# One AND over packed code bytes instead of four strided ones, in a decoder layer with 4-bit weights

## The chip, the cores and the metric

The kernel runs on one core of a Trainium2 chip. The metric is the device time of one execution in microseconds (us).

## What is computed

One decoder layer in float32 on 2048 tokens (8 sequences of 256) with 512 features: attention with 32 query heads and 8 key/value heads of 128, a sliding window of 64 positions, then a residual and a layer norm, then a gated feed-forward network whose weights are 4-bit codes with a scale for each block of 64, then a residual and a layer norm.

```python
def dequant_nf4(q, absmax, shape):
    w = NF4_CODE[q.reshape(-1)]
    w = w.reshape(-1, BLOCK) * absmax[:, None]
    return w.reshape(shape)
...
x = _layernorm(x + _L0_attn_ref(x, wq, wk, wv, wo), axis=-1)
x = _layernorm(x + _L0_ffn_ref(x, gate_q, gate_absmax, up_q, up_absmax, down_q, down_absmax), axis=-1)
```

## The kernel before

Every float32 matmul is made of three passes over operands that are split into a rounded high part (HI, copied by ScalarE) and a low part (LO, the rest, subtracted by VectorE in `low`, L682). These parts live in `x_parts` and in slices of one tile, `rounded`; so "rounded" in a row can be weights, queries, keys or probabilities.

The program has two stages. The attention stage has 64 steps, one for each pair of a group (8, with 4 query heads, one key and one value head) and a sequence (8). A step treats two of them at once: the `front` pair gets its projections (TensorE, L386), scores (L455, L457), the mask and row maxima (VectorE, L756, L764, L769) and exponentials (ScalarE, L588); the `back` pair, one behind, gets its probabilities turned (L415), its context (L436) and its output projection (L466). Softmax works on two halves c = 0, 1: ScalarE's exponentials give `row_sum`, VectorE inverts it (L775, `row_inv`), and GpSimd multiplies the probabilities by it (L336). In the last step of a group (`w_next`) the weights of the next group are split on the way: ScalarE copies three units of `w_raw` ahead of its exponentials (`split_w`, L631), and VectorE subtracts unit 0 behind the maxima and units 1 and 2 behind the bit planes. TensorE's projection of the next step waits for unit 1 with `w_lo`. In that next step (`first_of`) GpSimd splits the group's output weights (L348, L350) once its two multiplies are done.

Each step of the attention stage also decodes one chunk of the network's weights, 336 codes in each of 128 partitions. SyncE loads the chunk into `code_sb` as int32 (the code is the low byte of each word) and reloads it when `bits_ready` is raised. `take_bits` (VectorE) makes four planes `code_bits[:, bit, :]`, which hold code AND 1, 2, 4 and 8. `pair_values` (ScalarE, L605) makes eight candidates out of plane 0, and `merge` (VectorE, L689, three levels) picks one of them with planes 1 to 3 as masks. GpSimd scales and splits the result (L326 to L330), and SyncE parks it in HBM. The feed-forward stage reads it from there after the attention stage.

The order on every engine is the order of the code; engines wait for one another on semaphores only. On VectorE, `take_bits` stands between the two inversions in a usual step, and behind both in the `w_next` step:

```python
for c in range(2):
    dve.wait_ge(exp_done, front * 2 + c + 1)
    nc.vector.reciprocal(row_inv[:, c, :], row_sum[:, c, :]).then_inc(inv_ready, 1)
    if c == 0 and w_next is None and not ending:
        take_bits(front)
...
if w_next is not None:
    take_bits(front)
    split_w(w_next, 1)
    split_w(w_next, 2)
```

Of the kernel before, what the change touches and what calls it, by code (L numbers as in the profile page):

```python
# [24 lines left out]
ALU = mybir.AluOpType  # L25
ACT = mybir.ActivationFunctionType

P = 128
# [28 lines left out]
def decoder_layer(nc, x, xT, w_qkv, w_o, codes, absmax, masks, identity, out):  # L57
# [10 lines left out]
    CHUNKS, _, CW = codes.shape  # L68
# [9 lines left out]
    with ctx:  # L78
        def sb(name, shape, dt=F32):
            return ctx.enter_context(nc.sbuf_tensor(name, shape, dt))  # L80

        def sem(name):
            return ctx.enter_context(nc.semaphore(name))
# [47 lines left out]
        eps_sb = sb("eps_sb", [P, 1])  # L131
        ones = sb("ones", [P, 1])
        code_sb = sb("code_sb", [P, CW], mybir.dt.int32)
        code_bits = sb("code_bits", [P, 4, CW], mybir.dt.uint8)
        absmax_sb = sb("absmax_sb", [P, CW])
        pair_value = sb("pair_value", [P, 8, CW])
# [19 lines left out]
        codes_loaded, absmax_loaded = sem("codes_loaded"), sem("absmax_loaded")  # L156
# [23 lines left out]
        q_lo, k_lo, v_lo = sem("q_lo"), sem("k_lo"), sem("v_lo")  # L180
        masked = sem("masked")
        max_found, neg_max_ready, inv_ready = sem("max_found"), sem("neg_max_ready"), sem("inv_ready")
        bits_ready, merged = sem("bits_ready"), sem("merged")
        pt_lo, o_lo, y_added = sem("pt_lo"), sem("o_lo"), sem("y_added")
        eps_set, stats_done, var_done, rstd_done, x1_normed, x1_lo = (
            sem("eps_set"), sem("stats_done"), sem("var_done"), sem("rstd_done"), sem("x1_normed"),
# [344 lines left out]
        def _(act):  # L531
            def copy(dst, src):
                return nc.scalar.activation(dst, src, ACT.Copy)  # L533
# [6 lines left out]
            def step(front, b, back, back_b, back_g, w_next=None, first_of=None, last=False, ending=False):  # L540
                if front is not None:
                    for c in range(2):
                        act.wait_ge(q_done, front * 2 + c + 1)
                        copy(q_parts[:, HI, c, :, :].rearrange("p j (h q) -> p j h q", h=2),
                             PROJ[c][:, :].rearrange("p (h j q) -> p j h q", h=2, j=NB)).then_inc(q_hi, 1)
                if front is None:
                    for t in (0, 1):
                        split_x1(t)
                elif back is None:
                    for b_ in range(2, EARLY):  # L550
                        round_x(b_)
                if back is not None:
                    for bp in range(2):
                        act.wait_ge(probs_turned, back * 2 + bp + 1)
                        copy(pt_parts[:, HI, bp, :], TURN[bp]).then_inc(pt_hi, 1)
                if ending:
                    std(0)
                if front is None:
                    split_x1(2)
                if front is not None:  # L560
                    act.wait_ge(kv_done, front + 1)
                    copy(vT[:, :], PROJ[0][:, N:2 * N]).then_inc(vT_copied, 1)
                    copy(k_parts[:, HI, :], PROJ[0][:, 0:N]).then_inc(k_hi, 1)
                    if ending:

                        assert 2 * GC <= at[1]
                        act.wait_ge(kv_done, G * B)
                        act.wait_ge(parked_sem, 16 * -(-GC // CW))
                        load_ffn(0, 0)
                if back is not None:  # L570
                    for bp in range(2):
                        act.wait_ge(ctx_done, back * 2 + bp + 1)
                        copy(o_parts[:, HI, :, bp * P:(bp + 1) * P].rearrange("p h (k q) -> p k h q", k=2),
                             CTX[bp][:, :].rearrange("p (k h q) -> p k h q", k=2, h=HQ)).then_inc(o_hi, 1)
                if front is not None:
                    act.wait_ge(v_turned, front + 1)
                    copy(v_parts[:, HI, :, :].rearrange("p w d -> p (w d)"), PROJ[1][:, 0:3 * P]).then_inc(v_hi, 1)
                    if back is None:
                        for b_ in range(EARLY, LATE):
                            round_x(b_)  # L580
                    if w_next is not None:
                        act.wait_ge(kv_done, front + 1)
                        split_w(w_next)
                    for c in range(2):
                        act.wait_ge(neg_max_ready, front * 2 + c + 1)
                        for j in range(NB):
                            at_ = probs[:, c, j * P:(j + 1) * P]
                            e = nc.scalar.activation(at_, at_, ACT.Exp, bias=neg_max[:, c, j:j + 1], scale=SCALE,  # L588
                                                     accum_out=row_sum[:, c, j:j + 1])
                        e.then_inc(exp_done, 1)  # L590
                    if not ending:
                        pair_values(front)
                if front is None:
                    split_x1(3)
                    std(1)
                    pair_values(CHUNKS - 1)

            def pair_values(f):

# [28 lines left out]
            def split_w(g, first_unit=0):  # L628
                for u in range(first_unit, 3):
                    act.wait_ge(w_loaded[u], g * 16 + 16)  # L630
                    copy(w_parts[:, HI, u, :, :], w_raw[:, u, :].rearrange("p (k c) -> p k c", k=KT)).then_inc(w_hi, 1)  # L631
# [47 lines left out]
        def _(dve):  # L679
            def low(dst, src, hi):  # L680

                return nc.vector.tensor_tensor(dst, src, f32(hi), ALU.subtract)  # L682
# [11 lines left out]

            def take_bits(f):

                codes_u8 = code_sb[:, :].bitcast(mybir.dt.uint8).rearrange("p (c e) -> p c e", e=4)[:, :, 0]
                if not isinstance(f, int) or f > 0:
                    dve.wait_ge(merged, f * 3)
                dve.wait_ge(codes_loaded, f * 16 + 16)  # L700
                for bit in range(4):
                    i = nc.vector.tensor_scalar(code_bits[:, bit, :], codes_u8, 1 << bit, None, ALU.bitwise_and)  # L702
                i.then_inc(bits_ready, 1)

            def step(front, b, back, back_b, back_g, w_next=None, first_of=None, last=False, ending=False):
                if ending:
# [157 lines left out]

            nc.vector.memset(row_max[:, :, :], 0.0).then_inc(y_added, 2)
            nc.vector.memset(ones[:, :], 1.0).then_inc(ones_set, 1)
            for half in range(2):
                ks = slice(half * HALF, half * HALF + HALF)
                dve.wait_ge(x0_hi, half + 1)
                low(x_parts[:, LO, ks, 0:N], x_raw[:, 0, ks, :], x_parts[:, HI, ks, 0:N]).then_inc(x0_lo, 1)  # L870
                dve.wait_ge(w_hi if half else w_half_hi, 1)
                low(w_parts[:, LO, 0, ks, :],
                    w_raw[:, 0, half * UW // 2:(half + 1) * UW // 2].rearrange("p (k c) -> p k c", k=HALF),
                    w_parts[:, HI, 0, ks, :]).then_inc(w_lo if half else w_half_lo, 1)
# [129 lines left out]
```

## Time and profile before

| | |
|---|---|
| three executions | 1704.85, 1706.8 and 1707.34 us (median 1706.8) |
| span of the profiled execution, first to last instruction | 1703.5 us |
| what the median has beside that span | 3.3 us |
| TensorE busy (matmul / weight load) | 1663.3 / 1507.8 us |
| VectorE, ScalarE, GpSimd busy | 1166.4, 801.0, 416.0 us |
| mean granted TensorE clock | 0.995 of full speed |

Times in rows count from the span's start. The profiled execution's own time isn't listed apart from the three; its span is what sums are made against. Busy shares are means over both stages: the attention stage ends at about 1231 us, and all of the decoding work lies in it. PE is TensorE's matmuls, PEld its weight loads, DVE is VectorE, ACT ScalarE, POOL GpSimd.

### The profile page before, as it was taken

The page shows a single profiled execution, that of the slowest core. Times are in us where ns is not written, and L with a number is a line of the kernel's source. Part 1 is how long each engine was busy: PE and PEld are TensorE (multiplying, and loading weights), DVE is VectorE, ACT ScalarE, POOL GpSimd, SP SyncE. Part 2 cuts the span into 40 slices and gives each one's busy share as a digit, 9 for nine tenths or more (in the row PEclk, how much of TensorE's full clock was granted, in tenths as well). Part 3 has the DMA queues.
Part 4 walks back from the last instruction along what each step waited for, and adds up shares of the span by engine and source line. Part 5 has one row for each costly group of instructions (what it writes and reads, how often), then busy time and mean ns, then how long its engine had stood idle before and what let it go on. Part 6 is the DMA issues. An engine that isn't in the chain of part 4 may idle for free.

```text
span 1703.5 us, 31506 instructions
## 1 busy us (share of the span) xinstructions
PE 1663.3 (98%) x10528; PEld 1507.8 (89%) x10528; DVE 1166.4 (68%) x2869; ACT 801.0 (47%) x2288; POOL 416.0 (24%) x352
## 2 busy tenths in 40 slices
PE   6999999999999999999999999999999999999997
PEld 5899999999999999999999999899888888888886
DVE  7777877887787787778778777888953323323246
ACT  4556555655655565565556556555631111111112
POOL 5322422332242224225222422422200000000002
PEclk8999999999999999999999999999999999999999
DMA  6411211121112112111211211111220110110102
GB/s 205 169 44 35 80 49 44 36 94 32 44 56 74 36 45 94 32 44 38 93 32 44 98 32 32 45 36 32 103 82 5 70 74 0 74 74 0 74 0 99
DMA packets 52280, 100.27 MB, mean 59 GB/s; under 512 B 5024, under 2 KB 42016, under 8 KB 49440
## 3 DMA queue, kind: packets, MB, share of 16 engines
q1 hardware_dynamic: 50352, 77.94, 14.3%
q10 hardware_dynamic: 1904, 22.02, 3.3%
q8 instruction: 14, 0.23, 0.1%
q14 instruction: 10, 0.08, 0.0%
HBM read 73.73 MB, written 26.21 MB: 59 GB/s over the span
## 4 chain that ended last, share of the span: by engine, by line
PE 87%; DVE 8%; ACT 2%; issue 1%; DMA 1%; DVEq 0%; POOL 0%; SPq 0%; ACTq 0%; POOLq 0%
PE proj L386 29%; PE ctx L466 18%; PE middle L503 9%; PE proj L503 9%; PE middle L455 4%; PE middle L523 4%; PE ctx L523 4%; PE ctx L436 4%; PE middle L415 3%; DVE rounded L682 2%; DVE pair_value L689 2%; PE middle L457 2%; DVE probs L764 1%; PE proj L446 1%; DVE code_bits L702 1%
## 5 line engine op out<-in xcount | busy, mean ns | idle before, releaser
L386 PE MATMUL proj<-x_parts,rounded 128*128 (+1 forms) x4608 | 582.5, 285 | 11.7 <-DVE rounded L682 11.7
L386 PEld LDWEIGHTS proj<-x_parts,rounded 128*128 128x128 f32 x4608 | 567.5, 192 | 18.7 <-DVE rounded L682 7.4
L466 PE MATMUL ctx<-rounded 128*128 128x512 f32 x1536 | 364.7, 393 | 1.5 <-DVE rounded L682 1.5
L466 PEld LDWEIGHTS ctx<-rounded 128*128 128x128 f32 x1536 | 283.5, 188 | 59.5 <-issue 1.8
L682 DVE TENSOR_TENSOR rounded<-proj,rounded 128x512 fp32r<-128x512 f32 (+2 forms) x256 | 150.6, 589 | 208.5 <-ACT rounded L533 207.3
L588 ACT ACTIVATE probs<-probs,neg_max 128x128 f32<-128x128 f32 x512 | 199.6, 391 | 191.6 <-DVE neg_max L769 191.6
L689 DVE COPY_PREDICATED pair_value<-code_bits,pair_value 128x1344 f32<-128x1344 uint8 (+2 forms) x192 | 223.1, 1162 | 0.1
L605 ACT ACTIVATE pair_value<-code_bits 128x336 f32<-128x336 uint8 x512 | 198.3, 470 | 42.8 <-DVE code_bits L702 40.2
L326 POOL TENSOR_TENSOR pair_value<-pair_value,absmax_sb 128x336 f32<-128x336 f32 x64 | 58.1, 908 | 603.1 <-DVE pair_value L689 603.1
L336 POOL TENSOR_TENSOR probs<-probs,row_inv 128x512 f32<-128x512 f32 x128 | 139.1, 1089 | 223.3 <-DVE row_inv L775 223.3
L533 ACT ACTIVATE rounded<-proj 128x512 fp32r<-128x512 f32 (+2 forms) x256 | 130.1, 509 | 121.1 <-PE proj L386 120.7
L503 PE MATMUL middle<-x_parts,rounded 128*128 128x512 f32 x672 | 157.3, 389 | 0.0
L503 PE MATMUL proj<-x_parts,rounded 128*128 128x512 f32 x672 | 157.1, 389 | 0.0
L503 PEld LDWEIGHTS proj<-x_parts,rounded 128*128 128x128 f32 x672 | 126.1, 188 | 26.1
L503 PEld LDWEIGHTS middle<-x_parts,rounded 128*128 128x128 f32 x672 | 126.0, 188 | 26.1
L455 PE MATMUL middle<-rounded 128*128 128x256 f32 x512 | 128.8, 342 | 14.0 <-DVE rounded L682 14.0
L764 DVE CUSTOM_DVE_ANT_0 probs<-middle,probs 128x128 f32<-128x128 f32 x512 | 118.6, 287 | 18.5 <-DVE probs L756 0.2
L702 DVE TENSOR_SCALAR code_bits<-code_sb 128x336 uint8<-128x336 uint8 x256 | 123.7, 544 | 0.2
L666 ACT ACTIVATE raw<-proj 128x512 f32<-128x512 f32 x28 | 16.8, 598 | 225.1 <-PE proj L503 210.1
L373 POOL TENSOR_SCALAR acc<-acc,mean_var,rstd 128x512 f32<-128x512 f32 x6 | 13.2, 2207 | 432.0 <-DVE rstd L851 432.0
L901 DVE TENSOR_TENSOR raw<-proj,raw 128x512 f32<-128x512 f32 x28 | 19.4, 692 | 142.1 <-ACT raw L666 142.1
L457 PE MATMUL middle<-rounded 128*128 128x128 f32 x512 | 114.5, 224 | 0.0
(67 smaller groups left out, 2088.5 us busy)
## 6 DMA issues: line engine op xcount, KB each, us to landing
ffn_parts<-pair_value SPq DMA_DIRECT2D x64, 336.0 KB, 3.1
rounded<-ffn_parts ACTq DMA_DIRECT2D x7, 3072.0 KB, 10.1
raw<-w_qkv SPq DMA_DIRECT2D x23, 512.0 KB, 5.0
code_sb<-codes SPq DMA_DIRECT2D x64, 168.0 KB, 2.2
absmax_sb<-absmax SPq DMA_DIRECT2D x128, 84.0 KB, 2.8
raw<-w_o SPq DMA_DIRECT2D x8, 1024.0 KB, 7.8
acc<-xT SPq DMA_DIRECT2D x7, 512.0 KB, 9.5
out<-acc SPq DMA_DIRECT2D x3, 1024.0 KB, 4.3
```

What stands on the lines that cost most here:

```text
L336: nc.gpsimd.tensor_tensor(tiles, tiles, row_inv[:, c, :].unsqueeze(2).to_broadcast([P, NB, P]), ALU.mult).then_inc(probs_ready, 1)
L386: mm = nc.tensor.matmul(dst, w_parts[:, s, unit, k, col:col + P], x_parts[:, m, k, bass.ds(b * N, N)], start=(k == 0 and n == 0), stop=(k ...
L455: nc.tensor.matmul(score[:, c, j, :, :], q_parts[:, HI, c, j, :], k_parts[:, :, ws:ws + P], start=True, stop=False)
L457: mm = nc.tensor.matmul(score[:, c, j, 0, :], q_parts[:, LO, c, j, :], k_parts[:, HI, ws:ws + P], start=False, stop=True)
L466: mm = nc.tensor.matmul(CTX[tt][:, 0:D], o_parts[:, s, h, tt * P:(tt + 1) * P], wo_parts[:, m, h, :], start=(h == 0 and n == 0), stop=(h = ...
L503: mm = nc.tensor.matmul(GU[2 * c + kind], ffn_w[wbuf][:, st, i, col:col + P], x_parts[:, mv, k, tb * 512:(tb + 1) * 512], start=(k == 0 an ...
L523: mm = nc.tensor.matmul(DOWN[tt], hid[hbuf][:, st, c, tt * P:(tt + 1) * P], ffn_w[wbuf][:, mv, 4 + c, :], start=(c == 0 and n == 0), stop= ...
L588: e = nc.scalar.activation(at_, at_, ACT.Exp, bias=neg_max[:, c, j:j + 1], scale=SCALE, accum_out=row_sum[:, c, j:j + 1])
L605: pair = nc.scalar.activation(pair_value[:, k, :], code_bits[:, 0, :], ACT.Copy, bias=base, scale=slope)
L682: return nc.vector.tensor_tensor(dst, src, f32(hi), ALU.subtract)
L689: nc.vector.copy_predicated(view[:, :, 0, :], bit_mask(level, 8 >> level), view[:, :, 1 << (level - 1), :]).then_inc(merged, 1)
L702: i = nc.vector.tensor_scalar(code_bits[:, bit, :], codes_u8, 1 << bit, None, ALU.bitwise_and)
```

## The change

ScalarE packs the low bytes of the chunk into plane 3 of `code_bits` in one copy. VectorE then makes all four planes in one AND of 32-bit words: the packed plane, repeated four times, with a small constant tile `bit_of` whose four rows hold the byte 1, 2, 4 or 8 four times over, each word repeated along the row. The wait for the codes and for the merges of the chunk before moves with the copy to ScalarE, and VectorE waits for `packed` instead. Four memsets fill `bit_of` at the program's start.

```diff
@@ buffers
+        bit_of = sb("bit_of", [P, 4, 4], mybir.dt.uint8)
@@ ScalarE, step
                 if front is None:
+                    pack_codes(CHUNKS - 1)
                     for t in (0, 1):
                         split_x1(t)
...
                     if w_next is not None:
                         act.wait_ge(kv_done, front + 1)
                         split_w(w_next)
+                    if not ending:
+                        pack_codes(front)
                     for c in range(2):
                         act.wait_ge(neg_max_ready, front * 2 + c + 1)
...
+            def pack_codes(f):
+                act.wait_ge(codes_loaded, f * 16 + 16)
+                if not isinstance(f, int) or f > 0:
+                    act.wait_ge(merged, f * 3)
+                low_bytes = code_sb[:, :].bitcast(mybir.dt.uint8).rearrange("p (c e) -> p c e", e=4)[:, :, 0]
+                copy(code_bits[:, 3, :], low_bytes).then_inc(packed, 1)
@@ VectorE, take_bits
-                codes_u8 = code_sb[:, :].bitcast(mybir.dt.uint8).rearrange("p (c e) -> p c e", e=4)[:, :, 0]
-                if not isinstance(f, int) or f > 0:
-                    dve.wait_ge(merged, f * 3)
-                dve.wait_ge(codes_loaded, f * 16 + 16)
-                for bit in range(4):
-                    i = nc.vector.tensor_scalar(code_bits[:, bit, :], codes_u8, 1 << bit, None, ALU.bitwise_and)
-                i.then_inc(bits_ready, 1)
+                dve.wait_ge(packed, f + 1)
+                I32 = mybir.dt.int32
+                nc.vector.tensor_tensor(code_bits[:, :, :].bitcast(I32),
+                                        code_bits[:, 3:4, :].bitcast(I32).to_broadcast([P, 4, CW // 4]),
+                                        bit_of[:, :, :].bitcast(I32).to_broadcast([P, 4, CW // 4]),
+                                        ALU.bitwise_and).then_inc(bits_ready, 1)
@@ VectorE, start
+            for bit in range(4):
+                nc.vector.memset(bit_of[:, bit, :], 1 << bit)
```

On ScalarE, the `w_next` step reads as follows before, from the last copy of v over the copies of the next weights to the pair values (ISA and REGISTER_ALU rows prepare a wait):

```order
L533 ACTIVATE rounded<-proj 128x384
L630 ISA
L533 ACTIVATE rounded<-raw 128x1024 x3
L588 ACTIVATE probs,row_sum<-probs,neg_max 128x128 x8
L603 REGISTER_ALU
L605 ACTIVATE pair_value<-code_bits 128x336 x8
```

And so in the changed program:

```order
L534 ACTIVATE rounded<-proj 128x384
L641 ISA
L534 ACTIVATE rounded<-raw 128x1024 x3
L603 ISA
L605 REGISTER_ALU
L534 ACTIVATE code_bits<-code_sb 128x336
L592 ACTIVATE probs,row_sum<-probs,neg_max 128x128 x8
L616 ACTIVATE pair_value<-code_bits 128x336 x8
```

The copy of the codes, with its two waits, has come in between the weights and the exponentials.

On VectorE, the same step reads as follows before, from the split of unit 0 to the sums of the back pair:

```order
L682 TENSOR_TENSOR rounded<-raw,rounded 128x1024
L775 RECIPROCAL row_inv<-row_sum 128x4 x2
L699 REGISTER_ALU
L700 ISA
L702 TENSOR_SCALAR code_bits<-code_sb 128x336 x4
L824 REGISTER_ALU
L682 TENSOR_TENSOR rounded<-raw,rounded 128x1024
L824 REGISTER_ALU
L682 TENSOR_TENSOR rounded<-raw,rounded 128x1024
L805 TENSOR_TENSOR acc<-ctx,acc 128x512 x2
```

And so in the changed program:

```order
L693 TENSOR_TENSOR rounded<-raw,rounded 128x1024
L785 RECIPROCAL row_inv<-row_sum 128x4 x2
L710 TENSOR_TENSOR code_bits<-code_bits,bit_of 128x336
L834 REGISTER_ALU
L693 TENSOR_TENSOR rounded<-raw,rounded 128x1024
L834 REGISTER_ALU
L693 TENSOR_TENSOR rounded<-raw,rounded 128x1024
L815 TENSOR_TENSOR acc<-ctx,acc 128x512 x2
```

One instruction stands where four stood, and the two rows that prepare a wait are gone.

## Rows read from the trace of the kernel before

**Rows 1.** The page: busy us (share of the span) and instructions of each engine.

```profile
PE 1663.3 (98%) x10528; PEld 1507.8 (89%) x10528; DVE 1166.4 (68%) x2869; ACT 801.0 (47%) x2288; POOL 416.0 (24%) x352
```

**Rows 2.** TensorE's waits, 100 to 1200 us: who <- whom: us in total, times, longest.

```profile
PE middle L455 <- DVE rounded L682: 5.7, 7, 1.0
PE proj L386 <- DVE rounded L682: 3.3, 7, 0.5
```

**Rows 3.** Timeline, a `w_next` step: start, us, engine, line, operation [idle before <- releaser].

```profile
613.82 0.40 ACT L588 ACTIVATE probs<-probs,neg_max 128x128 f32<-128x128 f32 x1
...
615.69 0.40 ACT L588 ACTIVATE probs<-probs,neg_max 128x128 f32<-128x128 f32 x1 [0.22 <-DVE neg_max L769]
...
617.00 2.13 POOL L336 TENSOR_TENSOR probs<-probs,row_inv 128x512 f32<-128x512 f32 x2 [3.78 <-DVE row_inv L775]
...
617.27 3.05 PEld L386 LDWEIGHTS proj<-x_parts,rounded 128*128 128x128 f32 x24
617.37 0.18 DVE L775 RECIPROCAL row_inv<-row_sum 128x4 f32<-128x4 f32 x1 [0.45 <-ACT probs L588]
617.49 3.03 PE L386 MATMUL proj<-x_parts,rounded 128*128 128x256 f32 x24
617.58 2.23 DVE L702 TENSOR_SCALAR code_bits<-code_sb 128x336 uint8<-128x336 uint8 x4
619.73 2.35 DVE L682 TENSOR_TENSOR rounded<-raw,rounded 128x1024 fp32r<-128x1024 f32 x2
...
621.00 3.14 PE L386 MATMUL proj<-x_parts,rounded 128*128 128x256 f32 x24 [0.48 <-DVE rounded L682]
...
623.98 1.04 PE L415 MATMUL middle<-ident,probs 128*128 128x128 f32 x8
```

**Rows 4.** Single bit planes: 617.5 to 617.7, 634.9 to 635.1; ns min/median/max, first and last start.

```profile
L702 DVE TENSOR_SCALAR code_bits<-code_sb x1: 655/655/655, 617.6 to 617.6; 128x336 uint8<-128x336 uint8 x1
...
L702 DVE TENSOR_SCALAR code_bits<-code_sb x1: 336/336/336, 635.0 to 635.0; 128x336 uint8<-128x336 uint8 x1
```

**Rows 5.** Timeline of the next step (`first_of`) and the start of the one behind.

```profile
633.12 0.40 ACT L588 ACTIVATE probs<-probs,neg_max 128x128 f32<-128x128 f32 x1 [2.81 <-DVE neg_max L769]
...
635.00 1.91 DVE L702 TENSOR_SCALAR code_bits<-code_sb 128x336 uint8<-128x336 uint8 x4
635.11 1.12 POOL L336 TENSOR_TENSOR probs<-probs,row_inv 128x512 f32<-128x512 f32 x1 [2.60 <-DVE row_inv L775]
...
636.46 0.18 ACT L588 ACTIVATION_READ_ACCUMULATOR probs<-probs,neg_max 128x1 f32 x1
...
636.79 5.91 PE L386 MATMUL proj<-x_parts,rounded 128*128 x48
636.83 0.17 DVE L775 RECIPROCAL row_inv<-row_sum 128x4 f32<-128x4 f32 x1
...
637.08 1.04 POOL L336 TENSOR_TENSOR probs<-probs,row_inv 128x512 f32<-128x512 f32 x1 [0.85 <-DVE row_inv L775]
...
641.76 5.93 POOL L350 TENSOR_TENSOR rounded<-raw,rounded 128x2048 fp32r<-128x2048 f32 x1
...
642.54 1.04 PE L415 MATMUL middle<-ident,probs 128*128 128x128 f32 x8
...
645.18 3.29 DVE L689 COPY_PREDICATED pair_value<-code_bits,pair_value 128x672 f32<-128x672 uint8 x1
```

**Rows 6.** Groups by form: shapes xcount | busy us, mean ns | idle before.

```profile
L605 ACT ACTIVATE pair_value<-code_bits 128x336 f32<-128x336 uint8 x512 | 198.3, 470 | 42.8 <-DVE code_bits L702 40.2 <-DMA ffn_parts<-pair_value 2.6
...
L682 DVE TENSOR_TENSOR rounded<-raw,rounded 128x512 fp32r<-128x512 f32 x58 | 39.9, 687 | 2.9
...
L682 DVE TENSOR_TENSOR rounded<-raw,rounded 128x1024 fp32r<-128x1024 f32 x23 | 27.5, 1219 | 2.5 <-ACT rounded L533 2.4
```

**Rows 7.** Timeline of the first and of the closing attention step, two of ScalarE's rows.

```profile
34.51 3.10 ACT L605 ACTIVATE pair_value<-code_bits 128x336 f32<-128x336 uint8 x8 [0.23 <-DVE code_bits L702]
...
1219.40 1.08 ACT L533 ACTIVATE x_parts<-proj 128x512 fp32r<-128x512 f32 x2 [0.68 <-PE proj L479]
```

More of the change, by code:

```diff
@@ L182, in decoder_layer @@
         max_found, neg_max_ready, inv_ready = sem("max_found"), sem("neg_max_ready"), sem("inv_ready")
-        bits_ready, merged = sem("bits_ready"), sem("merged")
+        packed, bits_ready, merged = sem("packed"), sem("bits_ready"), sem("merged")
         pt_lo, o_lo, y_added = sem("pt_lo"), sem("o_lo"), sem("y_added")
```

## The prediction

> **What bounds the kernel now.** The page comes first: TensorE is busy for 1663.3 us of a span of 1703.5 us, VectorE for 1166.4, ScalarE for 801.0 [rows 1]. So an edit on VectorE can only be worth what TensorE waits for VectorE. Next come TensorE's waits, taken from 100 to 1200 us, which is the steady part of the 64 attention steps: there are just two, 5.7 us in 7 pieces ahead of the scores (L455) and 3.3 us in 7 pieces ahead of a projection (L386) [rows 2]. Seven pieces each, because weight groups change seven times; in every other step TensorE runs without a gap, and VectorE and ScalarE idle in it. The timeline around one change of group shows both places [rows 3 to 5]. The other six repeat it.
>
> *First place, the step in which the next group's weights are split* [rows 3]. ScalarE starts the exponentials of half 0 at 613.82 and of half 1 at 615.69, where it had waited only 0.22 us. VectorE inverts the sums of half 1 at 617.37, makes the four bit planes from 617.58 on for 2.23 us, and only then splits the second unit of weights (619.73). TensorE has ended its 24 projections of the first unit and needs that split: it restarts at 621.00 after 0.48 us of idle. The loss is larger than the idle. From the start of the two projections to the next transposes it takes 623.98 - 617.49 = 6.49 us here, and 642.54 - 636.79 = 5.75 us in the step that has no wait [rows 5]: 0.74 us each time.
>
> *Second place, one step later* [rows 5]. VectorE's second merge runs from 645.18 for 3.29 us, ending at 648.47, because GpSimd's L350 lasts until 641.76 + 5.93 = 647.69. The k low part stands behind the merge, and TensorE's scores behind that. Here the four bit planes take only 1.91 us.
>
> **Parts of the change.**
>
> *Removed from VectorE.* Alone, one bit-plane instruction takes 0.34 us (second row of [rows 4]); in the rows the four take 1.91 or 2.23 us, since one or two of them stand still while GpSimd's multiply L336 runs: the first one at 617.58 needed 655 ns and ended at 618.24, just after the multiply that began at 617.00 and takes about 1.04 us (half of 2.13) [rows 3, 4].
>
> *Added to VectorE.* One AND of 4 x 84 words, 336 elements with two SBUF inputs. No row has it. The nearest are the subtracts with two SBUF inputs: 687 ns for 512 elements and 1219 for 1024 [rows 6], so 1.04 ns an element and 0.50 us for 336. The lower bound is one present plane, 0.34 us [rows 4]; the upper is the whole 512-element row, 0.69 us. I take 0.50, the same form of instruction. In the usual step the AND would start at about 635.00, ahead of the multiply at 635.11, and hold it up by some 0.3 us; nobody waits for that product before the transposes at 642.54.
>
> *Added to ScalarE.* A copy of 336 strided bytes. The nearest row turns 336 bytes into floats in 470 ns, 0.39 us from one to the next (198.3 us over 512) [rows 6]; I take 0.4 and keep 0.4 to 0.8 for stride, register work and the two waits. It goes in ahead of the exponentials. In the usual step ScalarE idles 2.81 us there (first row of [rows 5]), which hides it whole. In the closing step it stands ahead of a copy with 0.68 us of idle (second row of [rows 7]), again enough. In the weight-splitting step there is no cover: half 0 starts 0.4 us late, half 1 only 0.4 - 0.22 = about 0.2 us late, so the sums are inverted at about 617.55. The codes it needs were fetched a step earlier, as now.
>
> *First place after the change.* The AND is issued at about 617.65 to 617.75. The first multiply holds it until about 617.91 (the present first plane ended at 618.24, less its own 0.34). Then it runs to 618.4. The second multiply is queued behind the first and moves back from 618.09 to begin in earnest at about 618.35, ending near 619.3. The weight split, issued at about 618.3, has two SBUF inputs too and stands until some 0.14 us before that end, as the first plane did (in earnest from 617.90, while the multiply's row ends at 618.04). So it begins in earnest at about 619.2 in place of 619.73, and TensorE can restart at 620.46 in place of 621.00. Gain 0.54 us; a residue of about 0.2 of the 0.74 stays, since the weight load would be free at 617.27 + 3.05 = 620.32. Bounds: if the AND stands behind both multiplies, the split begins 0.28 us earlier than now; if nothing holds the split, the whole 0.74 goes. I take 0.54 x 7 = 3.8 us (2.0 to 5.2).
>
> The rows show who stands behind whom; the Trainium skill says why it may be so: SBUF — State Buffer, section SBUF: two separate sides, has VectorE and GpSimd share a port pair as an exclusive lock, which a VectorE instruction with two SBUF inputs takes as well as one in a two-port mode, and whoever starts first keeps it to the end. By that page the AND does not get free of GpSimd and also delays it, so the gain here is the 0.54; were there no lock, it would be 0.74 and the sum 1.4 us larger. The 655 ns plane agrees with it.
>
> *Second place after the change.* The sums of half 1 are ready at 636.46 + 0.18 = 636.64, but inverted at 636.83, behind the planes. With the AND they are inverted at 636.67, 0.16 us sooner. The multiply (637.08) and GpSimd's two passes over the output weights behind it follow, the merge comes free 0.16 us sooner, and so do the scores. Taken at 0.16 x 7 = 1.1 us, bounds 0 (GpSimd bound by TensorE's y_done instead) and 1.2.
>
> *Start and end.* In the first step ScalarE's pair values wait 0.23 us for the planes (first row of [rows 7]), and TensorE waits for the copy behind them: 0.1 us, at most 0.2. The four new memsets are in VectorE's idle before its first input. In the closing step TensorE waits for nothing behind the planes: 0.
>
> *Everything else.* In the 50 steps or so around these 14 VectorE saves 1.4 us each, some 70 us in all, and ScalarE begins its pair values sooner: worth nothing, as TensorE has no gap in them. The planes hold the same values before and after, so merges cost the same.
>
> **Sum.** 3.8 + 1.1 + 0.1 = 5.0 us off the span, 1703.5 to 1698.5. The runs shown have a median of 1706.8, 3.3 us above the profiled span; I leave these 3.3 us as they are. Forecast 1701.8 us. A change of 0.2% is 3.4 us, about what a measurement here can tell from none.
>
> **Rivals.**
> 1. *The AND loses the race for GpSimd's pause.* If the copy on ScalarE delays the sums of half 1 past about 618, or the second multiply goes in first, the AND stands through both multiplies. The present planes show both outcomes, one held until 618.24, and the three behind it until 619.81 though each is 0.34 alone. Then only 0.28 x 7 = 2.0 us come at the first place, with the second 1.1: 3 us, 1703.8. For it: the margin is only 0.15 to 0.25 us. Against: the copy would have to cost twice the row.
> 2. *More is given back.* The split gets in between the multiplies or the AND is 0.34 us long: 5.2 + 1.2 + 0.2 = 6.6 us, 1700.2. For it: a split issued at 618.3 stands ahead of a multiply whose row now begins at 618.09, so little separates the two orders. Against: the second multiply is queued first.
> 3. *The change does not shorten anything that counts*: a word-wise AND with both inputs broadcast costs nearly what four planes do (some 1.9 us). Then 0 to 1 us: 1706.3. Against: rows 6 give 1.04 ns an element, which makes 336 of them 0.35 us and leaves the rest to a fixed part.
> 4. *Slower: ScalarE's new copy becomes the bound in the weight-splitting step.* Exponentials late, so both inversions, the multiplies and the split late. With T the time of the inversion of half 1, AND and the delayed multiply put the split at about T + 1.5, which passes the present 619.73 when T is over 618.2, thus when the copy costs over 1.1 us. At 2 us it would lose 0.9 x 7 = 6 us: 1713. For it: no cover stands there. Against: 470 ns in the nearest row, less than half of the point that decides.
>
> **How the numbers follow.** Forecast, with its own range 1700.3 to 1703.4: 0.57. Rival 1: 0.15. Rival 2: 0.15. Rival 3: 0.08. Rival 4: 0.05. Range for 8 in 10: from 1699.3, which is rival 2 with the scatter of a median, about 1 us, to 1704.9, which takes in rival 1 with the same scatter. Faster by over 0.2% (under 1703.4): the forecast nearly whole (its upper edge and the scatter take 0.03), rival 2, and a third of rival 1: 0.74. Within 0.2%: the rest of rival 1, rival 3, the edge: 0.20. Slower: rival 4 and a stray, 0.06.
>
> **What the changed profile would show.** VectorE busy about 1166 - 64 x 1.4 = 1076 us, ScalarE about 801 + 64 x 0.4 = 827. A row for the AND with a median near 0.50 us, longer in seven. TensorE's seven waits at L386 at 0 to 0.2 us each in place of 0.48; those at L455 at about 0.6 in place of 0.79. ScalarE's wait for the planes before the pair values gone, 42.8 us in 64 steps now [rows 6]. Wrong would be: waits at L386 unchanged (rival 1, 3), exponentials of the splitting step over 0.5 us late (rival 4), or a gap on TensorE at a place that has none now.

## The result, and the profile after

| | before | after |
|---|---|---|
| median (lowest to highest), us | 1704.9 (1704.31 to 1707.34), 7 runs | 1700.14 (1699.84 to 1700.4), 7 runs |
| span of the profiled execution, us | 1703.5 | 1698.1 |

The ratio is 0.9969, 95% interval 0.9958 to 0.998: 4.8 us faster by the medians, where 5.0 was forecast. The medians of before here take in the three executions shown ahead of the forecast and four more; two of those three (1706.8 and 1707.34) are the slowest of the seven.

The page of the changed kernel, busy time of each engine, beside [rows 1]:

```profile
PE 1663.3 (98%) x10528; PEld 1508.3 (89%) x10528; DVE 1088.5 (64%) x2681; ACT 824.9 (49%) x2352; POOL 422.0 (25%) x352
```

VectorE lost 78 us and ScalarE gained 24. The span moved by 5.4. TensorE's waits from 100 to 1200 us, beside [rows 2], have one row left:

```profile
PE middle L456 <- DVE rounded L693: 5.0, 7, 0.9
```

The 3.3 us ahead of the projection are gone, and the 5.7 ahead of the scores are 5.0. The first place, a weight-splitting step of the changed kernel (timeline: start, us, engine, line, operation [idle before <- releaser]), beside [rows 3]. "Held" is said of an instruction that stands still while its row runs on, as its row is then longer than the shortest of its kind; "free" is said of one that does not:

```profile
611.09 0.48 ACT L534 ACTIVATE code_bits<-code_sb 128x336 uint8<-128x336 uint8 x1
...
611.47 0.40 ACT L592 ACTIVATE probs<-probs,neg_max 128x128 f32<-128x128 f32 x1
...
613.04 0.40 ACT L592 ACTIVATE probs<-probs,neg_max 128x128 f32<-128x128 f32 x1
...
614.36 2.30 POOL L337 TENSOR_TENSOR probs<-probs,row_inv 128x512 f32<-128x512 f32 x2 [3.80 <-DVE row_inv L785]
...
614.73 0.18 DVE L785 RECIPROCAL row_inv<-row_sum 128x4 f32<-128x4 f32 x1 [0.45 <-ACT probs L592]
614.82 0.94 DVE L710 TENSOR_TENSOR code_bits<-code_bits,bit_of 128x336 int32<-128x336 int32 x1
614.85 6.09 PE L387 MATMUL proj<-x_parts,rounded 128*128 128x256 f32 x48
615.68 3.19 DVE L693 TENSOR_TENSOR rounded<-raw,rounded 128x1024 fp32r<-128x1024 f32 x2
...
620.77 1.04 PE L416 MATMUL middle<-ident,probs 128*128 128x128 f32 x8
```

TensorE runs both projections in one piece of 48. From their start to the transposes it takes 620.77 - 614.85 = 5.92 us, against 6.49 before and 5.75 in a step without a wait. So 0.57 us went and 0.17 stayed. The AND lasts 0.94 us here, held by GpSimd's first multiply, and the split of the second unit stands behind the second multiply: two splits take 3.19 us and took 2.35. The copy on ScalarE costs 0.38 us ahead of the exponentials (611.47 - 611.09), but the second inversion stands where it stood, 0.12 us ahead of TensorE's projections (617.37 and 617.49 before). Two things took the delay up. Counted from the start of TensorE's projections, the copy begins 3.76 us ahead, 0.09 us sooner than the exponentials did (3.67). And the second half now starts 1.57 us behind the first (613.04 - 611.47), where it was 1.87 (615.69 - 613.82): 0.30 us of slack, not 0.22.

The second place, the step behind it, beside [rows 5]:

```profile
631.94 1.21 POOL L337 TENSOR_TENSOR probs<-probs,row_inv 128x512 f32<-128x512 f32 x1 [2.65 <-DVE row_inv L785]
633.50 0.18 DVE L785 RECIPROCAL row_inv<-row_sum 128x4 f32<-128x4 f32 x1 [1.25 <-ACT probs L592]
...
638.44 5.93 POOL L351 TENSOR_TENSOR rounded<-raw,rounded 128x2048 fp32r<-128x2048 f32 x1
...
641.97 3.17 DVE L700 COPY_PREDICATED pair_value<-code_bits,pair_value 128x672 f32<-128x672 uint8 x1
...
645.66 0.39 PE L456 MATMUL middle<-rounded 128*128 128x256 f32 x1 [0.68 <-DVE rounded L693]
```

The merge is still held until GpSimd's long subtract ends (638.44 + 5.93 = 644.37), 0.12 us less than before (3.17 in place of 3.29), and TensorE's wait is 0.68 in place of 0.79.

The two new instructions and the pair values, groups by form (mean ns behind the busy time), beside [rows 6]:

```profile
L616 ACT ACTIVATE pair_value<-code_bits 128x336 f32<-128x336 uint8 x512 | 197.4, 468 | 10.1 <-DVE code_bits L710 7.7 <-DMA ffn_parts<-pair_value 2.2
...
L710 DVE TENSOR_TENSOR code_bits<-code_bits,bit_of 128x336 int32<-128x336 int32 x64 | 33.7, 527 | 0.0
...
L534 ACT ACTIVATE code_bits<-code_sb 128x336 uint8<-128x336 uint8 x64 | 31.0, 484 | 8.4 <-DVE pair_value L700 4.9 <-DMA code_sb<-codes 3.5
```

Where nothing holds the AND it takes 0.48 us. One change of group to the next, read at the scores behind it, takes 645.66 - 496.01 = 149.65 us, and took 648.98 - 498.65 = 150.33: 0.68 us, seven times 4.8 (the mean of all six such intervals gives 0.66, seven times 4.6). The remaining 0.7 of the span's 5.4 lie in the start. TensorE's last wait there ended at 61.39 and ends at 60.66.

### The profile page after: what moved, and what is told of

Same layout as the page of the kernel before. It is cut to its first block, busy times and chain, and to the rows that moved or that the text cites. A ratio compares the mean times of both kernels' runs of the same rounds, so it can differ in the third digit from the quotient of the medians.

```text
span 1698.1 us, 31382 instructions
## 1 busy us (share of the span) xinstructions
PE 1663.3 (98%) x10528; PEld 1508.3 (89%) x10528; DVE 1088.5 (64%) x2681; ACT 824.9 (49%) x2352; POOL 422.0 (25%) x352
## 4 chain that ended last, share of the span: by engine, by line
PE 92%; DVE 4%; issue 1%; ACT 1%; DMA 1%; POOL 0%; SPq 0%; DVEq 0%; ACTq 0%; POOLq 0%
PE proj L387 30%; PE ctx L467 20%; PE middle L504 9%; PE proj L504 9%; PE middle L456 5%; PE ctx L437 5%; PE ctx L524 4%; PE middle L524 4%; PE middle L416 3%; PE middle L458 2%; DVE pair_value L700 2%; PE proj L447 1%; DVE rounded L693 1%; ACT rounded L534 1%; ACT pair_value L616 0%
## 5 line engine op out<-in xcount | busy, mean ns | idle before, releaser
L387 PE MATMUL proj<-x_parts,rounded 128*128 (+1 forms) x4608 | 582.4, 285 | 7.5 <-DVE rounded L693 7.5
L387 PEld LDWEIGHTS proj<-x_parts,rounded 128*128 128x128 f32 x4608 | 568.0, 192 | 13.9 <-DVE x_parts L693 5.8
L616 ACT ACTIVATE pair_value<-code_bits 128x336 f32<-128x336 uint8 x512 | 197.4, 468 | 10.1 <-DVE code_bits L710 7.7
L337 POOL TENSOR_TENSOR probs<-probs,row_inv 128x512 f32<-128x512 f32 x128 | 145.3, 1138 | 210.5 <-DVE row_inv L785 210.5
L456 PEld LDWEIGHTS middle<-rounded 128*128 128x128 f32 x512 | 97.5, 190 | 15.1 <-DVE rounded L693 15.0
## 6 DMA issues: line engine op xcount, KB each, us to landing
rounded<-ffn_parts ACTq DMA_DIRECT2D x7, 3072.0 KB, 10.1
```

What stands on the lines that cost most here:

```text
L337: nc.gpsimd.tensor_tensor(tiles, tiles, row_inv[:, c, :].unsqueeze(2).to_broadcast([P, NB, P]), ALU.mult).then_inc(probs_ready, 1)
L387: mm = nc.tensor.matmul(dst, w_parts[:, s, unit, k, col:col + P], x_parts[:, m, k, bass.ds(b * N, N)], start=(k == 0 and n == 0), stop=(k ...
L456: nc.tensor.matmul(score[:, c, j, :, :], q_parts[:, HI, c, j, :], k_parts[:, :, ws:ws + P], start=True, stop=False)
L616: pair = nc.scalar.activation(pair_value[:, k, :], code_bits[:, 0, :], ACT.Copy, bias=base, scale=slope)
```

## The experiments

Each run stands beside executions of the kernel before on the same chip. "Group" is the time from one change of group to the next, always the third to the fourth, read in the profile: 150.33 us before and 149.65 in the changed kernel (at the scores, or at GpSimd's first pass over the output weights where the scores no longer wait). It leaves the start out, where profiles of kernels with the same planes differ by over 2 us (TensorE's last wait of the start ends at 60.29, 61.39 and 63.01 us in three that begin with strided planes).

### The change in seven steps, and in all others

```diff
@@ e1_split_steps, ScalarE and VectorE
-                    if not ending:
+                    if w_next is not None:
                         pack_codes(front)
...
                         if c == 0 and w_next is None and not ending:
-                            take_bits(front)
+                            take_bits_strided(front)     # the four planes of before
@@ e2_other_steps, ScalarE and VectorE
-                    if not ending:
+                    if not ending and w_next is None:
                         pack_codes(front)
...
                     if w_next is not None:
-                        take_bits(front)
+                        take_bits_strided(front)
```

> The pack copy and the AND only in the seven steps that split the next group's weights; the four strided planes in all other steps. Theory (the gain comes from TensorE's wait for the second weight unit in those steps, 0.56 us each, the merge released 0.12 us sooner in the step behind, and the start): only the first of the three is left, so 7 x 0.56 = 3.9 us faster than before, the scores' waits back at 0.79 us, the start as before. Rival (the gain is spread over all steps, since VectorE works 1.4 us less in each): 7 of 64 steps carry a tenth of the 4.8 us, so under 1 us.

> The reverse: the pack copy and the AND in the 57 other steps, the four strided planes in the seven weight-splitting steps. Theory: TensorE's seven waits of 0.48 us are back, the scores' waits stay at 0.68, the start keeps its 0.1 to 0.7 us: 0.8 + 0.1 to 0.7 = 0.9 to 1.5 us faster than before. Rival (spread over all steps): 4 us or more.

Measured: the seven steps alone give 1701.03 against 1705.16 us, ratio 0.9977 (0.9967 to 0.9986), 4.1 us. The others alone give 1703.47, 0.9991 (0.9982 to 1.0), 1.7 us, at the edge of the interval. By groups 149.77 us (0.56 less than before) and 150.19 (0.14 less). TensorE's waits of the second, one of the seven pairs:

```profile
621.61 2.65 PE L387 MATMUL proj<-x_parts,rounded 128*128 128x256 f32 x20 [0.48 <-DVE rounded L693]
649.43 0.39 PE L456 MATMUL middle<-rounded 128*128 128x256 f32 x1 [0.65 <-DVE rounded L693]
```

The first wait is back whole, the second stays short. In the run with the seven steps it is the other way round: no wait at L387, and 0.79 ahead of the scores. The 0.14 us of the second run is what its wait ahead of the scores lost (0.79 to 0.65), so the other steps give nothing. The gain sits in the two places, and spread evenly over the steps it is not.

### Position alone

```diff
@@ e3_before_reordered, the kernel before, VectorE
                     if w_next is not None:
-                        take_bits(front)
                         split_w(w_next, 1)
+                        take_bits(front)
                         split_w(w_next, 2)
```

> The kernel before with one edit: in the seven weight-splitting steps the four strided planes stand behind the split of the second unit, not ahead of it. No pack copy, no AND. Theory (only what stands ahead of that split on VectorE counts, not how the planes are made): the split comes right behind the inversions, and although it has to stand behind GpSimd's multiplies it ends in time; all or nearly all of the 0.74 us goes, 7 x 0.6 to 0.74 = 4.2 to 5.2 us, so as fast as the changed kernel or a little faster. Rival (VectorE's total work in the step counts, since everything behind the planes is late too): the wait moves to the third unit or to the scores, under 2 us faster.

Measured: 1711.22 us, ratio 1.0035 (1.0021 to 1.0049), 6.1 us slower than before. The timeline of the same step shows why both sides were wrong:

```profile
619.11 1.65 DVE L682 TENSOR_TENSOR rounded<-raw,rounded 128x1024 fp32r<-128x1024 f32 x1
619.13 5.92 PE L386 MATMUL proj<-x_parts,rounded 128*128 128x256 f32 x48
620.69 1.90 DVE L702 TENSOR_SCALAR code_bits<-code_sb 128x336 uint8<-128x336 uint8 x4
622.51 1.22 DVE L682 TENSOR_TENSOR rounded<-raw,rounded 128x1024 fp32r<-128x1024 f32 x1
622.70 3.10 ACT L605 ACTIVATE pair_value<-code_bits 128x336 f32<-128x336 uint8 x8 [3.72 <-DVE code_bits L702]
...
625.71 1.05 ACT L533 ACTIVATE rounded<-proj 128x512 fp32r<-128x512 f32 x2
626.31 0.69 DVE L682 TENSOR_TENSOR rounded<-proj,rounded 128x512 fp32r<-128x512 f32 x1 [1.39 <-ACT rounded L533]
...
627.06 3.13 PE L386 MATMUL proj<-x_parts,rounded 128*128 128x256 f32 x24 [1.14 <-DVE rounded L682]
```

The wait for the second unit is gone (48 in one piece), as expected. But the planes end at 622.59, ScalarE's eight pair values start only then, and the copy of the queries stands behind them on ScalarE, at 625.71. TensorE's next projection reuses the queries' bank and waits 1.14 us. The wait at L386 is 0.66 us longer than before and the mean wait ahead of the scores 0.2 (6.9 us in 7 in place of 5.7), together 5.9 us over seven. So the planes carry two deadlines in this step: the split behind them, which they missed by 0.48 us before, and the pair values ahead of the queries' copy, which take 3.1 us themselves. An AND of 0.94 us meets both.

### Who holds the AND

```diff
@@ e4_multiply_later, GpSimd
+                    if w_next is not None:
+                        pool.wait_ge(w_lo, w_next * 3 + 2)
                     for c in range(2):
                         pool.wait_ge(inv_ready, front * 2 + c + 1)
```

> The changed kernel, but in the seven weight-splitting steps GpSimd starts its two multiplies only when the second unit is split. Theory (the AND is 0.94 us long there, in place of 0.48, because GpSimd's first multiply holds it, and the split stands behind the second): the AND falls to 0.5 us in all steps, the split starts half a microsecond sooner, and the residue of 0.18 us per change of group goes: 1698.9, that is 7 x 0.18 = 1.3 us faster than the changed kernel. Rival (the AND is long there for another reason, such as ScalarE or DMA traffic): it stays at 0.94 and nothing changes. If the multiplies, some 2.5 us later, come too late for TensorE's transposes, a wait shows at the transposes.

Measured: 1699.55 us, ratio to before 0.9968 (0.9955 to 0.998), 0.6 us under the changed kernel and within the scatter by that alone. The group is 149.50 us, 0.15 less, which is 1.05 us over seven. The rows of the step:

```profile
615.73 0.48 DVE L712 TENSOR_TENSOR code_bits<-code_bits,bit_of 128x336 int32<-128x336 int32 x1
615.75 5.92 PE L389 MATMUL proj<-x_parts,rounded 128*128 128x256 f32 x48
616.13 2.35 DVE L695 TENSOR_TENSOR rounded<-raw,rounded 128x1024 fp32r<-128x1024 f32 x2
...
617.51 2.87 POOL L339 TENSOR_TENSOR probs<-probs,row_inv 128x512 f32<-128x512 f32 x2 [6.04 <-DVE rounded L695]
```

With GpSimd out of the way the AND takes 0.48 us and the two splits 2.35, and the 48 projections lose their last 0.17 us (5.92 here, 6.09 in the changed kernel). The multiplies start 2.25 us later against TensorE, and no wait shows at the transposes. ScalarE and the transfers are as before, so it was GpSimd's multiply that held them.

### A longer copy on ScalarE

```diff
@@ e5_pack_three_times, ScalarE, in the seven steps
+                for n in range(2):
+                    copy(code_bits[:, n, :], low_bytes)
                 copy(code_bits[:, 3, :], low_bytes).then_inc(packed, 1)
```

> The changed kernel with three pack copies, not one, in the seven weight-splitting steps (the two more write planes 0 and 1, which the AND overwrites). Theory: there the copy has no cover but the 0.22 us that ScalarE waited; two more, 0.38 us from one to the next, make the second inversion 0.76 us later and with it the AND, GpSimd's second multiply and the split; part of that was lost to GpSimd's first multiply anyway, so TensorE gets its unit some 0.5 us later: 7 x 0.5 = 3.5 us slower than the changed kernel, TensorE's waits of about 0.4 us back. Rival (ScalarE has slack of several us in these steps as in the others): no change.

Measured: 1701.46 us, ratio to before 0.998 (0.9971 to 0.9989); the group is 149.86 us, 0.21 more than the changed kernel's, 1.5 us over seven. The rival is out, but the size is under half of the theory's:

```profile
617.34 3.03 PE L387 MATMUL proj<-x_parts,rounded 128*128 128x256 f32 x24
...
617.92 0.18 DVE L787 RECIPROCAL row_inv<-row_sum 128x4 f32<-128x4 f32 x1 [1.14 <-ACT probs L592]
618.01 0.48 DVE L712 TENSOR_TENSOR code_bits<-code_bits,bit_of 128x336 int32<-128x336 int32 x1
...
620.52 1.21 PE L387 MATMUL proj<-x_parts,rounded 128*128 128x256 f32 x8 [0.15 <-DVE rounded L695]
```

The second inversion is 0.70 us later against TensorE, as worked out. The AND then comes when GpSimd's first multiply is over, takes 0.48 in place of 0.94, and gives 0.46 of it back.

### Four dense planes

```diff
@@ e6_four_planes_packed, VectorE
-                nc.vector.tensor_tensor(... ALU.bitwise_and).then_inc(bits_ready, 1)
+                for bit in range(4):
+                    i = nc.vector.tensor_scalar(code_bits[:, bit, :], code_bits[:, 3, :], 1 << bit, None, ALU.bitwise_and)
+                i.then_inc(bits_ready, 1)
```

> The changed kernel with the pack copy, but VectorE makes the four planes in four instructions from the packed, dense bytes, not in one AND of words. Theory (what counts is how many microseconds and how many chances to be held by GpSimd stand ahead of the split): four dense planes cost as much as four strided ones, 0.33 us each alone and about 1.9 to 2.2 us beside GpSimd, and the copy on ScalarE is added: as before or up to 1 us slower than before. Rival (the stride of 4 bytes was what cost): the planes fall to well under 1.9 us and most of the 4.8 us comes.

Measured: 1704.13 us, ratio 0.9991 (0.9982 to 1.0), 1.1 us under before at the edge of the interval. The four planes, groups by form:

```profile
L710 DVE TENSOR_SCALAR code_bits<-code_bits 128x336 uint8<-128x336 uint8 x256 | 122.8, 540 | 0.0
```

The strided ones took 123.7 us in 256, 544 ns each. The wait of 0.48 us is back in all seven steps. So neither the stride nor the move of the loads to ScalarE carries the gain; one instruction in place of four does. The microsecond that it does have was not expected. The groups (150.27 us, 0.06 less) give 0.4 of it, where the scores' wait is 0.72 us in place of 0.79: without the two rows that prepare a wait the planes of the step behind start 0.09 us behind the first inversion in place of 0.14 and take 1.88 us in place of 1.91, so that the second inversion comes 0.08 us sooner. The rest can't be told from scatter.

### The other wait

In the changed kernel the scores still wait for a merge that GpSimd's subtract over 2048 columns holds. Four runs cut it into four, for the first group's weights at the program's start too:

```diff
@@ e7_wo_split_in_quarters, and e9_before_quarters on the kernel before
-                nc.gpsimd.tensor_tensor(lo, wo_raw, f32(hi), ALU.subtract).then_inc(wo_lo, 1)
+                for n in range(4):
+                    cols = slice(n * 512, n * 512 + 512)
+                    i = nc.gpsimd.tensor_tensor(lo[:, cols], wo_raw[:, cols], f32(hi[:, cols]), ALU.subtract)
+                i.then_inc(wo_lo, 1)
@@ e8_quarters_and_later_multiply: with the wait of e4_multiply_later
@@ e10_quarters_and_start: e8, and the late inputs' low parts in four as well
+                for k in range(KT):
+                    i = nc.gpsimd.tensor_tensor(x_parts[:, LO, k, b * N:(b + 1) * N], x_raw[:, b, k, :],
+                                                f32(x_parts[:, HI, k, b * N:(b + 1) * N]), ALU.subtract)
+                i.then_inc(x_lo, 1)
```

> The changed kernel with GpSimd's low part of the output weights (one instruction over 2048 columns, 5.9 us) made in four instructions of 512. Theory (the merge of the step behind a change of group is held by that one instruction until its end): the merge gets in between two quarters, waits at most 1.3 us in place of 2.4, TensorE's wait of 0.68 us ahead of the scores shrinks to nothing and with it the restart behind it: up to 7 x 1.0 = 7 us, at least 3 us faster than the changed kernel. Rival (the merge is slow because GpSimd and VectorE share bandwidth, whatever the pieces): the merge stays at 3.3 us and nothing changes, or GpSimd's four fixed costs make it slower.

> The same with GpSimd's multiplies behind the second unit's split in the seven steps as well. The two gains should add: 1.0 us under the run with quarters alone.

> The kernel before, with GpSimd's low part of the output weights in four instructions of 512 and nothing else. Theory (the two waits per change of group have separate causes): the wait ahead of the scores goes, the start gains what the run with quarters gained there (some 2.5 us), and the wait of 0.48 us for the second unit stays: 1705.2 - 7 x 1.05 - 2.5 = 1695.4. The change then keeps its first term, 7 x 0.56 = 3.9 us, on top, but not its second, since the merge is no longer held. Rival (one cause, VectorE's load): the quarters alone do little or the change adds nothing to them.

> The run with quarters and later multiplies, with GpSimd's three low parts of the late inputs at the start (1024 columns each) in four instructions each as well. Theory: the first step's merges (3.3 and 2.2 us there, 1.7 and 0.5 free) are held by these; in pieces they are held less, and 0.5 to 2 us of the start go. Rival: TensorE waits there for the parked weights' transfer and for ScalarE's copies, and GpSimd's fixed costs eat the rest: no change.

Measured:

| | us | ratio to before (interval) |
|---|---|---|
| quarters | 1690.41 | 0.991 (0.9895 to 0.9925) |
| quarters, later multiplies | 1689.78 | 0.9908 (0.9893 to 0.9923) |
| quarters on the kernel before | 1695.09 | 0.9939 (0.9925 to 0.9952) |
| quarters, later multiplies, late inputs | 1693.14 | 0.9926 (0.9913 to 0.994) |

With quarters, GpSimd's four pieces and the merge in the step behind a change of group:

```profile
633.09 7.01 POOL L353 TENSOR_TENSOR rounded<-raw,rounded 128x512 fp32r<-128x512 f32 x4
...
636.62 1.11 DVE L703 COPY_PREDICATED pair_value<-code_bits,pair_value 128x672 f32<-128x672 uint8 x1
```

The merge takes 1.11 us where it took 3.17, though GpSimd works 1.1 us longer; TensorE has no wait left from 59 to 1206 us, and a group takes 148.70 us, 0.95 less than in the changed kernel. That is 6.7 us, as expected; the other 3 were not, and lie in the start, where TensorE's wait for the first step's keys (ahead of the scores) fell from 7.59 to 3.75 us. Two subtracts of VectorE stand ahead of those keys' low part, beside GpSimd's first subtract of output weights. In the changed kernel and with quarters they read:

```profile
18.00 8.25 DVE L693 TENSOR_TENSOR x_parts<-acc,x_parts 128x1024 fp32r<-128x1024 f32 x2
...
19.47 4.38 DVE L696 TENSOR_TENSOR x_parts<-acc,x_parts 128x1024 fp32r<-128x1024 f32 x2
```

The later multiplies bring the group to 148.53 us, 0.17 less, which is 1.2 us over seven, where 1.0 was expected; by the medians it is 0.6. On the kernel before, quarters give 10.1 us and leave the wait of 0.48. The change gives 4.7 us on top by the medians; its group with quarters is 0.60 us shorter (148.70 against 149.30), 4.2 us over seven, and so close to the first place's 3.9 alone, as expected. The two causes are separate.

In the last run the first step's merge is free (1.69 us in place of 3.29), and the start still got slower. Behind its rows stands TensorE's row of the run without that cut:

```profile
35.86 11.00 POOL L372 TENSOR_TENSOR x_parts<-acc,x_parts 128x256 fp32r<-128x256 f32 x12 [1.23 <-DVE x_parts L700]
...
36.52 1.69 DVE L707 COPY_PREDICATED pair_value<-code_bits,pair_value 128x1344 f32<-128x1344 uint8 x1
...
56.40 3.09 ACT L623 ACTIVATE pair_value<-code_bits 128x336 f32<-128x336 uint8 x8 [6.97 <-DMA ffn_parts<-pair_value]
...
60.75 5.38 PE L394 MATMUL proj<-x_parts,rounded 128*128 x24 [5.04 <-DVE rounded L700]
...
58.25 3.14 PE L392 MATMUL proj<-x_parts,rounded 128*128 x24 [0.21 <-DVE rounded L698]
```

GpSimd's part takes 11.0 us in place of 9.1. The reload of `acc` waits for it (SyncE has issued its second transfer at 47.25 us, where it was 44.99). The parked weights' transfer is issued 1.67 us later than without the cut (50.11 and 48.44) and takes 6.2 us to land where it took 5.4; ScalarE waits 6.97 us for it, and TensorE restarts 2.50 us later (60.75 and 58.25). A second loss follows, of TensorE's clock. These are the stretch from 62 to 64 us with the cut and without it (matmuls, weight loads, VectorE, ScalarE, GpSimd: busy us and instructions; then the granted clock as a share of full speed, the DMA share and GB/s):

```profile
62.00:64.00 2.00, 2.00 (x11) 2.00 (x11) 2.00 (x5) 0.00 (x0) 0.00 (x0) 0.50 0.06 25
...
62.00:64.00 2.00, 2.00 (x19) 1.98 (x18) 1.97 (x5) 1.85 (x5) 0.53 (x1) 1.00 0.00 0
```

After the 5.04 us without a matmul the granted clock is 0.50, the lower level of 1.2 GHz, until about 66 us, and the 24 projections take 5.38 us in place of 3.14; after a wait of 0.21 us it is 1.00. The two losses, 2.50 + 2.24 us, are the 4.7 us between the two profiled spans (1692.2 and 1687.5). The expectation was 0.5 to 2 us faster; by the medians it is 3.4 slower than without the cut.

## Why the prediction came out as it did

- *What bounds the kernel.* Right, and shown by the pair of runs with the change in seven steps and in all others: VectorE's 78 us are worth nothing outside the two places.
- *Removed and added on VectorE.* 0.50 us taken for a free AND, 0.48 measured. The four planes' 2.23 us in the splitting step became 0.94. VectorE's busy time was put at 1076 us and is 1088.5: the planes gave the 90 us (123.7 - 33.7), but the splits of 1024 columns, which now stand held behind the second multiply, took 5.9 us more, and the rest lies in smaller rows. ScalarE was put at 827 and is 824.9. Its wait for the planes was to go whole; 7.7 of the 42.8 us stayed, 1.1 us in each of the seven steps, with no wait of TensorE behind it.
- *First place.* 0.54 us forecast, 0.57 measured, seven times 4.0 against 3.8. The residue was put at 0.2 and is 0.17. The AND was to end 0.91 us behind the start of TensorE's projections (618.4 - 617.49), and does (615.76 - 614.85). GpSimd holding the AND and then the split is shown by the run that starts the multiplies later. The rule of the Trainium skill that was weighed here (SBUF — State Buffer, section SBUF: two separate sides: one port pair, exclusive, kept to the end of the instruction) agrees with 0.94 against 0.48 us, and with the merge that 512-column pieces free.
- *The copy on ScalarE.* 0.4 us forecast, 0.38 measured as the delay it makes. Its effect on the second inversion was mis-sized: 0.2 us later forecast, none measured, since the slack was 0.30 + 0.09 us and not 0.22. That was harmless, since the AND stood behind the first multiply at any rate. Rival 4 named the right mechanism for a longer copy, but the run with three copies lost only 0.21 us a group, because a later AND is no longer held.
- *Second place.* 0.16 us forecast, 0.11 to 0.12 measured (0.79 to 0.68 us), 0.8 us in all against 1.1: the exponentials of that half end some 0.03 us later, and the inversion comes behind them. The multiply behind the first inversion was to be held 0.3 us by the AND; its row is 1.21 us, 0.17 over the second one's 1.04.
- *Start.* 0.1 us forecast, 0.7 in the profile. The term as worked out is there: at TensorE's last wait ahead of the parked weights' transfer the changed kernel leads by 0.15 us (47.90 against 48.05), 0.08 of which it had before the first step's planes. Most of the 0.7 is that transfer, which ScalarE waits for before and after:

```profile
56.30 3.10 ACT L616 ACTIVATE pair_value<-code_bits 128x336 f32<-128x336 uint8 x8 [2.05 <-DMA ffn_parts<-pair_value]
```

  Before it was released at 57.04, 0.74 us later, though the transfer was issued only 0.15 us later. In other profiles this place lies elsewhere: TensorE's last wait of the start ends at 60.29 us with strided planes (the reordered run) and at 62.56 with the AND (three copies). What of the 0.7 belongs to the change stays open; the runs can't tell it from that scatter.
- *Sum.* 4.0 + 0.8 = 4.8 us in the groups, and 4.8 by the medians; the forecast 5.0 was 3.8 + 1.1 + 0.1. The forecast was the absolute time 1701.8, from a median of 1706.8; with four more runs the kernel before has 1704.9, so that the measured 1700.14 lies 1.7 us under it although the difference fits. Taken alone, that time would speak for rival 2 (1700.2), and it lies just under the forecast's own range (from 1700.3); it is inside the wide range. The profiled spans, which share one base, were put at 1698.5 and are 1698.1.
- *Rivals 1 and 3* are out by the timeline: the AND was held by one multiply, not two, and costs 0.48 us. *Rival 2* is out too: the AND is not 0.34 us long, the two splits are held (3.19 us in place of 2.35), and 0.17 us of the 0.74 stayed.

## What to carry to other kernels

When one engine is bound and another edits work off its path, find the few places where the bound engine waits, and ask there what stands ahead of the awaited instruction and who holds that. An instruction in such a place can have a second deadline on another engine's queue: moving the planes met one and missed the other, and only shortening them met both. In these runs the length of the single GpSimd instruction set how long a VectorE instruction with two inputs in SBUF stood; four short ones cost 1.1 us of GpSimd and gave back two. And a run that looks slower by one wait can have lost more than that wait: read the granted clock behind it.

## What the runs showed that was not expected

- A GpSimd subtract over 2048 columns, 5.9 us, cost the kernel more than the four planes: cutting it gave 9.7 us on the changed kernel and 10.1 on the one before. The fastest kernel here has the change, the quarters and the later multiplies: 1689.78 us, ratio 0.9908 (0.9893 to 0.9923), 10.4 us under the changed kernel by the medians.
- Shorter pieces of GpSimd are not a rule of their own. Where GpSimd itself releases a chain of transfers, as for the late inputs, the 1.9 us that it took longer made TensorE restart 2.50 us later. Behind its wait of 5.04 us TensorE's granted clock was 0.50 for some 5 us more, which cost another 2.24 us.
- A delay can free an instruction: with the second inversion 0.70 us later, the AND was 0.46 us shorter.
